# A three-layer forward pass: delta-rule solve steps placed by size, loads asked for in another order, a second block of expert rows by one-hot products

## Chip, core and metric

One core of a Trainium2 chip runs the whole pass as a single launch. The metric is the device time of one execution in microseconds; the median of several executions counts.

## The reference, cut to what matters

Three residual layers run one after another on x (2 x 512 tokens for the last, 512 wide): a cross attention with fp8-rounded projections, a gated delta rule, and a mixture of 8 experts of which each token takes 2.

```python
catq = _div_clamp_fp8(jnp.concatenate([core, xout], -1), proj_smooth)      # cross attention's end
y0 = jnp.einsum('bsi,oi->bso', catq, wproj) * (proj_in_scale * proj_w_scale)

qkv, z = x @ w_qkv, x @ w_z                                                # delta rule
q, k, v = split(silu(conv(qkv)))
A = where(strict, -(k_beta @ k.T) * decay, 0)                              # per chunk and head
attn = solve_triangular(eye - A, eye, lower=True, unit_diagonal=True)
v_c, k_cumdecay = attn @ v_beta, attn @ (k_beta * exp(g))
def step(state, inp):                                                      # scan over chunks
    v_new = v_i - kcd_i @ state
    o_i = q_i * exp(g_i) @ state + where(lower, q_i @ k_i.T * d_i, 0) @ v_new
    state = state * exp(g_last) + (k_i * exp(g_last - g_i)).T @ v_new
out = (rmsnorm(o) * norm_w * silu(z)) @ w_out

top_w, top_e = top_k(softmax(x @ gate_w.T), 2)                             # experts
y = y + w_full[:, e] * ((silu(x @ w1[e].T) * (x @ w3[e].T)) @ w2[e].T)     # e = 0..7
x = x + layer(layernorm(x))                                                # each of the three
```

## The kernel before

The program is written for each engine by hand, with semaphores; each engine runs its list in order. TensorE (PE) multiplies in a form of three products: every 32-bit operand is split into a rounded high half (made on ScalarE, ACT) and a low half (the difference, made on VectorE, DVE, or on GpSimd, POOL), and high x high, low x high and high x low are summed (lines L103 to L105). SyncE's queue (SP) issues nearly all loads, in one order; a wait on SP holds every load behind it.

**Start (s1 functions, 0 to 60 us).** Four tiles of x are normalized and turned on PE (L447), scaled on ACT (quantize_x0_ac, L295), rounded to fp8 on DVE (to L219) and multiplied (project_pe, L437 and L438) by twelve weight blocks. The first weight is scaled and split in two halves by first_weight_ac (L309, L312); later ones by L318 and L326; POOL makes the low halves (L409). A weight's buffer is loaded again after its low half is made.

**Output projection (s4 functions, 1797 to 1863).** Eight lots j = 0 to 7. Each needs one weight load pw_load(j) with its high half (split_proj_ac, L1316) and low half (split_proj_dv, L1412), and two cat tiles: cat_load(u) on SP, scaling on ACT (L1309), rounding on DVE (quantize_cat_dv, to L1407). PE multiplies at L1343.

**Delta rule (s5 functions, 1863 to 2395).** A list stage_order() holds the steps of all engines in one order. First come 96 positions s; at each, PE multiplies one 512-wide block of w_qkv or w_z ("mm", L103 to L105, with weights wr loaded into three buffers at L1691, high half wqh at L1805 on ACT, low half wql at L2053 on DVE or L1960 on POOL), and the block of an earlier position goes through the convolution (L1869 on ACT, L2109 on DVE), silu (L1832) and transposes (L1987). In bursts of four positions out of nine, "build" makes a chunk's q and k products (L2011, from qk loaded back from memory at L1715) and the decayed coupling at (from the gates gb, L1713; DVE lines L2125 and L2130). core_load(m) asks for qk and gb together, after at_out and kq_done of the former user of the buffer. The triangular solve of a system (8 chunks of all heads at once) is 31 steps k = 31 to 1 on DVE, each a product and a sum over k x (32 - k) columns (L2142, L2145); "system" loads the matrix and the step k = 31 clears zz (L2135), after the former solution has been stored in z_d. There are four systems. Then come the core's 32 positions t (p0 to p3: products with the state, L2025, L2040, L2047, DVE's cv L2152, a last scaling p3 on ACT for n < OUT_AC and on DVE for others), with the builds 16 to 31 and the solves 1 to 3 between them.

**Experts (s8 functions, 2490 to the end).** Logits are made (L2530), the top two picked on DVE (route_dv), positions counted by products with constant tiles, and the tokens' rows scattered by POOL to xs_d by expert (L2469, eight indirect transfers), so that each of NBLK blocks of 128 rows has one expert. Block 0's rows are made on PE by products with a one-hot tile "chosen" (first_rows_pe, L2538); other blocks' rows are loaded by xs_load (L2412) and turned on PE (xs_turn_pe, L2512). Each block has two halves u, each with three weight chunks: w1 and w3 (up_pe) and w2 (down_pe). A chunk is loaded by SP (L2441, six buffers), rounded on ACT (L2577) and its low half made on DVE (L2635). SP waits for the blocks' experts before the sixth load, and asks for block 3's rows before the eleventh; that xs_load waits until the rows of block 1 are turned and POOL has read block 1's rows (row_keep_po, L2449).

## Time and profile before

| | |
|---|---|
| time, median of 3 runs | 2803.39 us (2802.55 to 2803.71) |
| profiled execution | 2804.3 us, of which the span is 2802.5 |
| busy share of the span | PE 95%, DVE 66%, ACT 57%, POOL 18% |
| granted clock of PE, mean over the span | 0.981 of full |

An engine's busy time counts its instructions, not its waits. The span is the time from the first to the last instruction of one profiled execution; all times of rows are from its start. A wait is put down to the semaphore that came last. PEclk is the share of full speed that PE was granted; its two levels are 1.2 and 2.4 GHz, so 0.50 is the lower one.

### The profile page before, as it was taken

To read this page: it belongs to the slowest core of one execution; us is meant where nothing else is said; L and a number is where in the kernel's file an instruction comes from. 1 tells how busy PE (TensorE), PEld (TensorE's weight loads), DVE (VectorE), ACT (ScalarE), POOL (GpSimd) and SP (SyncE) were. 2 spreads that over 40 slices of the span, in tenths; PEclk is the share of its full clock that TensorE was granted. 3 is DMA by queue.
4 is the path that set the end of the run, shared out by engine and by line. 5 is a ranking of instruction groups with operands and counts; after the bars stand their busy time and mean duration, and the time that the engine had idled before them with its cause. 6 is when DMAs were issued, how large, how long until landed. Compare 5 with 4: busy or idle time off the path is not lost.

```text
span 2802.5 us, 39442 instructions
## 1 busy us (share of the span) xinstructions
PE 2653.7 (95%) x13682; PEld 2204.4 (79%) x13682; DVE 1862.9 (66%) x4746; ACT 1597.0 (57%) x3020; POOL 505.2 (18%) x428
## 2 busy tenths in 40 slices
PE   6889999999999999999999999989998888998999
PEld 5678787887887887887887878868876778777887
DVE  7847648548557557466476386668658776668997
ACT  7946436436435445345354364446776676956776
POOL 4402002002012011011020020014442332012111
PEclk9989999999999999999999999999999999999999
DMA  3442012022021031030130121436666542549996
GB/s 124 136 126 82 10 56 90 15 73 68 20 83 54 24 103 30 24 101 18 40 96 10 54 81 45 168 102 164 168 184 177 137 110 67 184 176 364 374 371 230
DMA packets 255061, 317.90 MB, mean 113 GB/s; under 512 B 128712, under 2 KB 166216, under 8 KB 241808
## 3 DMA queue, kind: packets, MB, share of 16 engines
q1 hardware_dynamic: 251392, 310.03, 35.2%
q0 software_dynamic: 3040, 5.08, 0.7%
q8 instruction: 111, 1.82, 0.3%
q14 instruction: 86, 0.70, 0.1%
q10 hardware_dynamic: 432, 0.27, 0.0%
HBM read 274.22 MB, written 46.98 MB: 115 GB/s over the span
## 4 chain that ended last, share of the span: by engine, by line
PE 75%; DVE 10%; ACT 5%; DMA 3%; issue 3%; SPq 2%; POOL 2%; POOLq 0%; DVEq 0%; ACTq 0%
PE ps L103 20%; PE ps L105 20%; PE ps L104 20%; PE ps L873 3%; PE ps L829 3%; PE ps L901 2%; DVE lnw L2142 1%; PE ps L854 1%; DVE zz L2145 1%; PE ps L894 1%; DVE cv L2109 1%; DMA ca<-cat_d 1%; PE ps L1987 1%; PE ps L579 1%; ACT qn L380 1%
## 5 line engine op out<-in xcount | busy, mean ns | idle before, releaser
L1243 POOL TENSOR_TENSOR lnw<-lnw,half 128x8 f32<-128x8 f32 x88 | 144.4, 1641 | 1217.5 <-DVE lnw L963 1217.5
L103 PE MATMUL ps<-whf,cth 128*128 128x512 f32 (+1 forms) x832 | 336.3, 404 | 1.7 <-ACT kn L1116 1.7
L103 PE MATMUL ps<-cnh,pth 128*128 128x512 f32 (+1 forms) x832 | 329.9, 397 | 6.5 <-issue 6.5
L105 PE MATMUL ps<-whf,ctl 128*128 128x512 f32 (+1 forms) x832 | 326.1, 392 | 0.0
L104 PE MATMUL ps<-wlf,cth 128*128 128x512 f32 (+1 forms) x832 | 325.1, 391 | 0.0
L104 PE MATMUL ps<-cnl,pth 128*128 128x512 f32 (+1 forms) x832 | 324.9, 391 | 0.0
L105 PE MATMUL ps<-cnh,ptl 128*128 128x512 f32 (+1 forms) x832 | 324.5, 390 | 0.0
L2635 DVE TENSOR_TENSOR ml<-mr,mh 128x2048 fp32r<-128x2048 f32 x90 | 203.3, 2287 | 27.0 <-ACT mh L2577 27.0
L1154 ACT ACTIVATE pr<-ps,sm 128x1601 f32<-128x1601 f32 x56 | 89.6, 1600 | 206.1 <-DVE sm L1016 206.1
L1179 ACT ACTIVATE xo<-ps 128x128 f32<-128x128 f32 x64 | 17.7, 277 | 311.7 <-PE ps L901 311.7
L1035 DVE TENSOR_TENSOR ptl<-ps,pth 128x512 fp32r<-128x512 f32 (+1 forms) x256 | 139.0, 585 | 78.8 <-ACT pth L1166 78.4
L958 DVE BATCH_NORM_STATS2 lnw<-ps 128x6 f32<-128x128 f32 (+1 forms) x832 | 175.7, 284 | 17.4 <-PE ps L105 17.4
L103 PEld LDWEIGHTS ps<-cnh,pth 128*128 128x128 f32 (+1 forms) x832 | 156.3, 188 | 38.7 <-ACT kn L1116 8.0
L105 PEld LDWEIGHTS ps<-whf,ctl 128*128 128x128 f32 (+1 forms) x832 | 153.1, 184 | 37.6
L105 PEld LDWEIGHTS ps<-cnh,ptl 128*128 128x128 f32 (+1 forms) x832 | 156.2, 188 | 33.3
L104 PEld LDWEIGHTS ps<-cnl,pth 128*128 128x128 f32 (+1 forms) x832 | 156.6, 188 | 30.8
L103 PEld LDWEIGHTS ps<-whf,cth 128*128 128x128 f32 (+1 forms) x832 | 153.6, 185 | 34.4 <-issue 3.4
L104 PEld LDWEIGHTS ps<-wlf,cth 128*128 128x128 f32 (+1 forms) x832 | 153.8, 185 | 31.7
L103 PE MATMUL ps<-xh,wqh 128*128 128x512 f32 x384 | 162.1, 422 | 12.6 <-DVE wql L2053 11.3
L2109 DVE SCALAR_TENSOR_TENSOR cv<-ps,cw,cv 128x504 f32<-128x504 f32 (+2 forms) x192 | 140.9, 734 | 38.8 <-ACT cv L1869 34.2
L2577 ACT ACTIVATE mh<-mr 128x2048 fp32r<-128x2048 f32 x90 | 165.8, 1918 | 0.0
L1128 ACT ACTIVATE kq<-ps,vec 128x512 f32<-128x512 f32 (+1 forms) x208 | 146.5, 757 | 16.7 <-PE ps L829 16.7
(349 smaller groups left out, 6380.4 us busy)
## 6 DMA issues: line engine op xcount, KB each, us to landing
mr<-in_moe SPq DMA_DIRECT2D x90, 1024.0 KB, 7.0
ctr<-in_ctxt SPq DMA_DIRECT2D x96, 256.0 KB, 3.0
pr<-in_ctxn SPq DMA_DIRECT2D x96, 256.0 KB
wv<-in_wv SPq DMA_DIRECT2D x64, 256.0 KB, 2.8
wr<-in_wqkv SPq DMA_DIRECT2D x64, 256.0 KB, 2.9
wvf<-in_wattn SPq DMA_DIRECT2D x11, 1024.0 KB, 4.9
ca<-cat_d SPq DMA_DIRECT2D x16, 512.0 KB, 3.9
qk_d<-cv SPq DMA_DIRECT2D x32, 256.0 KB, 3.3
```

The source lines that it names most:

```text
L103: pe.matmul(dst, lh, rh, start=first, stop=False)
L104: pe.matmul(dst, lh, rl, start=False, stop=False)
L105: return pe.matmul(dst, ll, rh, start=False, stop=last)
L829: f = pe.transpose(bank(4 + p)[:, 128 * g:128 * g + w], src[0:w, 4 * p + g, :], ident[0:w, 0:w])
L958: t = vs(dv.bn_stats(bns[0:w, s, g, :], src[:, 128 * g:128 * g + 128]))
L1035: dv.tensor_tensor(ptl[0:n, 4 * w:4 * w + q, :], src, pth[0:n, 4 * w:4 * w + q, :].bitcast(fp32), ALU.subtract).then_inc(p_low, 1)
L1128: ac.activation(kf[:, 4 * p:4 * p + 4, o:o + w], bank(4 + p).rearrange("p (g t) -> p g t", g=4)[:, :, 0:w], ACT.Identity, scale=vec[:, 30: ...
L1154: ac.activation(pr[:, s, :], ps[:, 0:SC], ACT.Exp, scale=SCALE, bias=nb[:, s:s + 1], accum_out=rsum[:, s:s + 1]).then_inc(p_exp, 1)
L1243: po.tensor_tensor(rs[0:w, s, :], nv[0:w, s, :], half[0:w, 0:8], ALU.pow).then_inc(kx_rs, 1)
L2109: f = dv.scalar_tensor_tensor(dst[:, :, j:64], src[:, :, 0:64 - j], cw[:, 4 * c + 3 - j:4 * c + 4 - j], dst[:, :, j:64], ALU.mult, ALU.add)
L2577: ac.activation(mh[:, q % 6, :], mr[:, q % RAW, :], ACT.Copy).then_inc(mo_high.sem, 1)
L2635: dv.tensor_tensor(ml[:, q % 6, :], mr[:, q % RAW, :], mh[:, q % 6, :].bitcast(fp32), ALU.subtract).then_inc(mo_low.sem, 1)
```

## The change

- Start: ACT's first_weight_ac(ac, 1) and its wait go behind all of the input scalings of the first weight; PE runs 14 products of the identity with itself before the first projection.
- Output projection: SP asks for cat tiles 9, 10 and 11 earlier among the weight loads; ACT and DVE split weights earlier in their lists.
- Delta rule: core_load becomes qk_load, which waits only for kq_done and is asked for at the second and fourth position of a burst, and gate_load, which keeps its place; bursts move by one position. A solve's steps are handed out by a budget of 180 + k (32 - k) for a step, over s = 63 to 82 for system 0; system 1 is asked for at s = 84 instead of 78 and its steps run from 88, 18 of them before the core and 13 in it. Fetches of the solution are spread over s = 92 to 96. In the core the third solve starts at t = 15 instead of 14, OUT_AC is 20 instead of 11, and squares are asked for from t = 4 on.
- Experts: 9 more products of the identity after the logits; block 1's rows come from one-hot products (second_rows_dv, first_rows_pe(pe, 1)) after the first up product, and no longer from xs_load and xs_turn_pe. xs_load of that block stays, for POOL.

The diff, with unchanged lines left out:

```diff
             for c in range(2):
...
-            ac.wait_ge(d_wb, 16)
-            first_weight_ac(ac, 1)
             for c in range(2, 4):
...
+            ac.wait_ge(d_wb, 16)
+            first_weight_ac(ac, 1)
             for c in range(4):
                 if c % 2 == 0:
...
             for j in range(1, 12):
...
+        def keep_busy_pe(pe, b, n):
+            for _ in range(n):
+                pe.matmul(bank(b)[:, 0:128], ident, ident, start=True, stop=True)
         def project_pe(pe, j):
...
                     if c % 2 == 1:
...
+            keep_busy_pe(pe, 0, 14)
...
             for j in range(12):
                 if j + 1 < 12:
...
                     if b == 7 and g == 7:
+                        cat_load(sp, 9)
...
         def s4_sp(sp):
-            cat_load(sp, 9)
...
+            cat_load(sp, 10)
...
-            cat_load(sp, 10)
+            cat_load(sp, 11)
+            pw_load(sp, 6)
...
-            cat_load(sp, 11)
-            pw_load(sp, 6)
...
+            split_proj_ac(ac, 4)
...
-            for j in range(4, 7):
+            for j in range(5, 8):
...
-                if j < 6:
-                    scale_cat_ac(ac, 2 * j + 4)
-                    scale_cat_ac(ac, 2 * j + 5)
-            split_proj_ac(ac, 7)
+                if j < 7:
+                    scale_cat_ac(ac, 2 * j + 2)
+                    scale_cat_ac(ac, 2 * j + 3)
...
         def s4_pe(pe):
             for j in range(8):
...
         def s4_dv(dv):
...
-            split_proj_dv(dv, 2)
...
-            split_proj_dv(dv, 3)
-            quantize_cat_dv(dv, 10)
-            quantize_cat_dv(dv, 11)
-            for j in range(4, 8):
+            for j in range(2, 8):
...
-                if j < 6:
-                    quantize_cat_dv(dv, 2 * j + 4)
-                    quantize_cat_dv(dv, 2 * j + 5)
+                if 4 <= j < 7:
+                    quantize_cat_dv(dv, 2 * j + 2)
+                    quantize_cat_dv(dv, 2 * j + 3)
...
-        OUT_AC = 11
+        OUT_AC = 20
...
             def solving(i):
                 for k in range(31, 0, -1):
...
-                yield "solved", i, 0
...
             def building(n):
...
             def some(steps, n):
-                for _ in range(n):
-                    if (step := next(steps, None)) is not None:
-                        yield step
+                while n > 0 and (step := next(steps, None)) is not None:
+                    yield step
+                    n -= 180 + step[2] * (32 - step[2])
...
             for s in range(NPOS + 5):
...
                 if s == 38:
...
-                burst, r = divmod(s - 41, 9)
+                burst, r = divmod(s - 42, 9)
                 if 0 <= burst < 4:
                     if r < 4:
...
                         if r % 2:
...
-                if s == 58:
+                if s == 60:
...
-                if s == 78:
+                if 63 <= s < 83:
+                    yield from some(steps, 170 if burst < 4 and 4 <= r < 8 else 800)
+                if s == 83:
...
+                if s == 84:
+                    yield "solved", 0, 0
...
-                if s >= 61 and s != 79 and s != 80:
-                    yield from some(steps, 2 if s < 78 else 1 + s % 2)
-                if s == 88:
-                    for p in range(3):
-                        yield "fetch", p, 0
-                    for p in range(2):
-                        yield "fetch_coupling", p, 0
+                if 88 <= s < NPOS:
+                    yield from some(steps, 700)
+                if s >= 92:
+                    if s < 95:
+                        yield "fetch", s - 92, 0
+                    elif s < 97:
+                        yield "fetch_coupling", s - 95, 0
...
             for t in range(36):
                 if t < 32:
...
-                yield from some(steps, 2)
+                yield from some(steps, 400 if t < 3 else 700)
                 if 0 <= t - 1 < 32:
...
                 for _ in range(2 if t < 3 else 1):
...
                 if 0 <= t - 2 < 32:
...
-                yield from some(steps, 3)
+                yield from some(steps, 400 if t < 3 else 800 if t < 15 else 1000)
                 if 0 <= t - 3 < 32:
...
-                if t in (5, 13, 21):
+                if t in (4, 14, 22):
...
-                    solved_to = (5, 13, 21).index(t) + 1
-                if t in (6, 14):
+                    solved_to = (4, 14, 22).index(t) + 1
+                    yield "solved", solved_to, 0
+                if t in (6, 15):
...
-                if t in (5, 13):
+                if t in (5, 14):
...
                 if t >= 2 and t % 2 == 0 and t // 2 + 1 < 16:
...
-                if t >= 13:
-                    for _ in range(2):
-                        if squares <= t - 4 and squares < 28:
-                            yield "square", squares, 0
-                            squares += 1
-                            if squares % 2 == 0:
-                                yield "rms", squares // 2 - 1, 0
+                if squares <= t - 4 and squares < 28:
+                    yield "square", squares, 0
+                    squares += 1
+                    if squares % 2 == 0:
+                        yield "rms", squares // 2 - 1, 0
                 if t in (20, 28, 31, 33):
...
         def qk_of(n):
...
-        def core_load(sp, m):
-            f, over = 2 * (m % 2), m >= 8 and m % 4 >= 2
+        def core_former(m):
+            return 2 * m - 2 if m < 10 else 2 * m - 6
+        def core_over(m):
+            return m >= 8 and m % 4 >= 2
+        def qk_load(sp, m):
+            f = 2 * (m % 2)
             if m in (10, 11):
...
             elif m >= 2:
-                former = 2 * m - 2 if m < 10 else 2 * m - 6
-                sp.wait_ge(*at_out.at(former))
-                sp.wait_ge(*kq_done.at(former))
+                sp.wait_ge(*kq_done.at(core_former(m)))
+            sp.dma_start((qk2 if core_over(m) else qk)[:, f:f + 2, :, :].rearrange("p f a t -> p (f a) t"),
+                         qk_d[m // 4, :, 8 * (m % 4):8 * (m % 4) + 8, :]).then_inc(d_qk[m % 4], 16)
+        def gate_load(sp, m):
+            f = 2 * (m % 2)
+            if m in (10, 11):
+                sp.wait_ge(qkv_done, NPOS)
+            elif m >= 2:
+                sp.wait_ge(*at_out.at(core_former(m)))
             for b in range(2):
-                sp.dma_start((gb2 if over else gb)[64 * b:64 * b + 64, f:f + 2, :, :, :].rearrange("p f h a t -> p (f h) a t"),
+                sp.dma_start((gb2 if core_over(m) else gb)[64 * b:64 * b + 64, f:f + 2, :, :, :].rearrange("p f h a t -> p (f h) a t"),
...
-            sp.dma_start((qk2 if over else qk)[:, f:f + 2, :, :].rearrange("p f a t -> p (f a) t"),
-                         qk_d[m // 4, :, 8 * (m % 4):8 * (m % 4) + 8, :]).then_inc(d_qk[m % 4], 16)
...
         def coupling_store(sp, n):
...
                 if step == "mm":
                     if i + 5 < NPOS:
...
-                    burst, r = divmod(i - 42, 9)
+                    burst, r = divmod(i - 43, 9)
+                    if 0 <= burst < 4 and r in (1, 3):
+                        qk_load(sp, 2 * burst + 2 + r // 2)
                     if 0 <= burst < 4 and 4 <= r < 8:
...
                         if r % 2:
-                            core_load(sp, 2 * burst + 2 + (r - 4) // 2)
+                            gate_load(sp, 2 * burst + 2 + (r - 4) // 2)
                 elif step == "evict" and gate_of(i - 1) is not None:
...
                 elif step == "turn" and i < 32:
                     for q in range(3):
...
                     for q in range(2):
-                        core_load(sp, q)
+                        qk_load(sp, q)
+                        gate_load(sp, q)
                 elif step == "load" and 10 <= i < 16:
-                    core_load(sp, i)
+                    qk_load(sp, i)
+                    gate_load(sp, i)
                 elif step == "second" and i >= 16:
...
                 elif step == "system":
...
-        chosen = sb8("chosen", [128, 4, 128])
+        chosen = sb8("chosen", [128, 2, 4, 128])
+        pos1 = sb8("pos1", [128, 4, 2])
...
             if k == 0:
+                pe.wait_ge(*xT_high.at(j + 1))
...
             if u >= 2:
                 if k == 0:
...
         def xs_turn_pe(pe, j):
...
-            if j > 0:
-                pe.wait_ge(*xT_low.at(j))
+            pe.wait_ge(*xT_low.at(j))
             for c in range(4):
...
-        def first_rows_pe(pe):
-            pe.wait_ge(*picked.at(4))
+        def first_rows_pe(pe, j):
+            pe.wait_ge(*picked.at(4 * j + 4))
+            if j == 1:
+                pe.wait_ge(*xT_high.at(1))
+                pe.wait_ge(*xT_low.at(1))
             for c in range(4):
                 for i in range(4):
-                    f = pe.matmul(bank(7)[:, 128 * c:128 * c + 128], xn[:, i, 128 * c:128 * c + 128], chosen[:, i, :],
+                    f = pe.matmul(bank(7)[:, 128 * c:128 * c + 128], xn[:, i, 128 * c:128 * c + 128], chosen[:, j, i, :],
...
                 if i > 0:
...
+            keep_busy_pe(pe, 3, 9)
...
-            first_rows_pe(pe)
+            first_rows_pe(pe, 0)
             for u in range(NU + 2):
                 if u == 2:
...
-                    xs_turn_pe(pe, 1)
                 if u < NU:
...
+                if u == 0:
+                    first_rows_pe(pe, 1)
                 if 1 <= u <= NU and u != 2:
...
                 if u % 2 == 1 and 3 <= u < NU - 1:
...
                 if u == 2:
...
-                    xT_high_ac(ac, 1)
                 if u < NU:
...
                 if 1 <= u <= NU and u != 2:
                 for q in range(max(3 * u + 2, 4), 3 * u + 5):
                     if q < 3 * NU:
...
+                if u == 0:
+                    xT_high_ac(ac, 1)
...
         def chunk_low_dv(dv, q):
             if q < 3 * NU:
...
             for i in range(4):
-                dv.tensor_scalar(chosen[:, i, :], rt[:, 272 + NBLK:400 + NBLK], first[:, i:i + 1], None,
+                dv.tensor_scalar(chosen[:, 0, i, :], rt[:, 272 + NBLK:400 + NBLK], first[:, i:i + 1], None,
...
+            t_pos = vs(dv.tensor_scalar(pos1[:, :, :], posf[:, :, :], -127.0, None, ALU.add))
...
+            return t_pos
+        def second_rows_dv(dv, t_pos):
+            count = rt[:, 272 + NBLK:400 + NBLK]
+            dv.wait_ge(dv_step, t_pos)
+            for i in range(4):
+                t = vs(dv.tensor_scalar(chosen[:, 1, i, :], count, pos1[:, i, 0:1], None, ALU.is_equal))
+            for i in range(4):
+                dv.wait_ge(dv_step, t - 3 + i)
+                dv.scalar_tensor_tensor(chosen[:, 1, i, :], count, pos1[:, i, 1:2], chosen[:, 1, i, :],
+                                        ALU.is_equal, ALU.add).then_inc(picked.sem, 1)
...
         def row_weight_dv(dv, j):
...
         def s8_dv(dv):
-            route_dv(dv)
+            t_pos = route_dv(dv)
...
+            second_rows_dv(dv, t_pos)
...
             for u in range(NU + 2):
                 if u == 2:
...
-                    xT_low_dv(dv, 1)
                 elif 1 <= u <= NU:
...
                 if u % 2 == 1 and 3 <= u < NU - 1:
                 if u % 2 == 1 and u >= 3:
...
+                if u == 0:
+                    xT_low_dv(dv, 1)
                 if u < NU:
...
```

## Rows read from the trace of the kernel before

**Rows 1.** Windows: us, then busy us by engine, PEclk, DMA share, GB/s.
```profile
1797.00:1863.00 66.00, 60.73 (x272) 49.28 (x271) 42.87 (x57) 23.97 (x28) 1.85 (x2) 1.00 0.55 189
...
2030.00:2220.00 190.00, 168.84 (x737) 135.56 (x735) 135.54 (x256) 126.88 (x294) 60.92 (x63) 0.94 0.61 166
2220.00:2395.00 175.00, 146.89 (x1115) 138.50 (x1116) 119.25 (x268) 125.41 (x447) 59.76 (x64) 0.94 0.43 105
...
2490.00:2545.00 55.00, 41.34 (x203) 34.81 (x202) 37.29 (x75) 23.58 (x25) 20.71 (x21) 0.81 0.63 245
2545.00:2790.00 245.00, 245.00 (x1138) 199.72 (x1136) 224.52 (x164) 189.89 (x162) 40.49 (x37) 1.00 0.94 356
```

**Rows 2.** Timeline of ACT, 11 to 36: start, duration, [idle before <-releaser].
```profile
13.26 1.32 ACT L309 ACTIVATE wvf<-wvf,vec 128x512 f32<-128x512 f32 x2
...
15.53 0.89 ACT L295 ACTIVATE yb<-lnT,rsc 128x256 bf16<-128x256 f32 x2
...
34.97 1.34 ACT L318 ACTIVATE wvf<-wvf,vec 128x512 f32<-128x512 f32 x2 [0.97 <-DMA wvf<-in_wattn]
```

**Rows 3.** Timeline of PE, 6 to 32: its first product.
```profile
21.00 0.77 PE L437 MATMUL ps<-whf,xq 128*128 128x512 f32 x1 [7.22 <-DVE xq L219]
```

**Rows 4.** Waits of PE, 1797 to 1863: total us, times, longest us.
```profile
PE ps L1343 <- DVE pwlA L1412: 4.1, 2, 3.0
```

**Rows 5.** Timeline of ACT, 1800 to 1826.
```profile
1824.10 1.33 ACT L1309 ACTIVATE yb<-ca,rsc 128x512 bf16<-128x512 f32 x2 [8.64 <-DMA ca<-cat_d]
```

**Rows 6.** Waits of PE, 2030 to 2220.
```profile
PE ps L103 <- DVE wql L2053: 11.3, 3, 4.2
PE ps L2011 <- DMA qk<-qk_d: 5.1, 2, 3.2
```

**Rows 7.** Windows, the stretch that begins with the wait for qk.
```profile
2045.00:2062.00 17.00, 16.80 (x66) 13.78 (x67) 3.57 (x5) 10.99 (x27) 9.01 (x11) 0.81 0.63 181
```

**Rows 8.** Waits of DVE, 2160 to 2185.
```profile
DVE zz L2135 <- DMA z_d<-zz: 4.6, 1, 4.6
DVE lnw L2142 <- DMA cv<-at_d: 4.2, 1, 4.2
```

**Rows 9.** Line L2142, half of a solve step, 2060 to 2130: ns min/median/max.
```profile
L2142 DVE TENSOR_TENSOR lnw<-cv,zz x18: 213/400/1306, 2092.5 to 2129.3; 128x252 f32<-128x252 f32 x2, 128x255 f32<-128x255 f32 x2, 128x31 f32<-128x31 f32 x1, 128x60 f32<-128x60 f32 x1
```

**Rows 10.** Windows of the core.
```profile
2226.10:2231.40 5.30, 5.30 (x17) 4.58 (x18) 0.93 (x5) 2.05 (x5) 0.00 (x0) 0.50 0.43 159
2231.40:2248.00 16.60, 14.64 (x104) 13.32 (x103) 13.21 (x21) 14.82 (x36) 14.43 (x19) 0.98 0.56 140
...
2272.00:2309.00 37.00, 29.12 (x206) 26.93 (x206) 34.22 (x80) 22.82 (x73) 9.54 (x13) 0.91 0.20 49
2309.00:2355.00 46.00, 37.36 (x299) 35.60 (x299) 34.10 (x93) 31.70 (x164) 16.41 (x10) 0.96 0.39 95
```

**Rows 11.** Waits of PE, 2220 to 2395.
```profile
PE ps L2040 <- DVE cv L2152: 11.0, 8, 3.2
```

**Rows 12.** Line L2125, 2231 to 2251: ns min/median/max.
```profile
L2125 DVE TENSOR_TENSOR aqC<-gb,kqs x14: 405/668/860, 2233.1 to 2250.0; 64x256 f32<-64x256 f32 x14
```

**Rows 13.** Page, parts 5 and 6: experts' weights (mean ns; us to landing).
```profile
L2635 DVE TENSOR_TENSOR ml<-mr,mh 128x2048 fp32r<-128x2048 f32 x90 | 203.3, 2287 | 27.0 <-ACT mh L2577 27.0
...
L2577 ACT ACTIVATE mh<-mr 128x2048 fp32r<-128x2048 f32 x90 | 165.8, 1918 | 0.0
...
mr<-in_moe SPq DMA_DIRECT2D x90, 1024.0 KB, 7.0
```

**Rows 14.** Timeline of PE, second block's rows and third block's first product.
```profile
2535.98 1.11 PE L2512 MATMUL ps<-cst,xs 128*128 128x128 f32 x4 [5.58 <-DMA xs<-xs_d]
...
2555.45 0.39 PE L103 MATMUL ps<-mh,xTh 128*128 128x512 f32 x1
```

**Rows 15.** Timeline of POOL, then of SP's queue, 2500 to 2560.
```profile
2537.00 0.21 POOL L2449 TENSOR_TENSOR wmul<-xs,mine 128x8 f32<-128x8 f32 x1
...
2537.82 13.77 SPq L2441 DMA_DIRECT2D mr<-in_moe  x6
```

## The prediction

> **What bounds the kernel now.** I read the windows of busy time by stretch first, since the share of the whole span says little: TensorE (PE) is gapless over most of it, so time can only be won where PE stands still or runs at the lower of its two clock levels (1.2 instead of 2.4 GHz). In each row [rows 1] PE's loss is the stretch's length less PE's busy time, plus length times (1 less the granted clock): 66.0 - 60.73 = 5.3 us in the output projection; 190 - 168.84 = 21.2 us idle and 190 x 0.06 = 11.4 us of clock in the later half of the delta rule's projections, 32.6 in all; 175 - 146.89 = 28.1 and 10.5 in its core; 55 - 41.34 = 13.7 and 10.4 at the experts' head. The clock also reads low while PE stands, so the second figure is a ceiling. From 2545 to 2790 PE is busy 245.00 of 245, so what is won before that reaches the end, as long as the experts' weights keep up. Next I read, for each lossy stretch, PE's waits, and then the waiting engine's own waits.
>
> **The change part by part.**
>
> *Start.* ACT's second pair of first weights, 2.27 us from 13.26 to 15.53 [rows 2], goes behind the last two input scalings, so VectorE (DVE) quantizes, and PE's first product (which stood 7.22 us behind DVE [rows 3]) starts, some 2.3 us sooner. But ACT then hangs on the fourth weight's transfer (idle until 34.97, released by a DMA [rows 2]), whose buffer comes free by GpSimd's (POOL's) split of the second weight, and that split starts only about 0.65 us sooner since it waits for the later of quantization and high half. I take -0.65 us, between 0 and -2.3. The 14 keep-busy products fill idle PE time ahead of a product that is ready later than they end: nothing, since PE's start doesn't set this stage; if that cover were gone they would cost some 0.2 to 0.4 us each.
>
> *Output projection.* PE's largest wait is 3.0 us for DVE's low half of a weight (L1412), two waits of 4.1 in that form [rows 4]. DVE was late because ACT sat 8.64 us for a cat tile [rows 5] that was queued on SP behind weight loads. The change asks for cat 9 to 11 one place sooner each, ahead of weights, and splits weights before it quantizes. Cat 9 is now issued before SP's wait for the last attention product; its own buffer is free by then, so the two weight loads queued behind aren't held. DVE's work per weight (a split and two quantizations) is then in time for all of PE's eight equal lots, and the whole 5.3 us [rows 1] goes. If one tile still lands late, about 1 us of it stays. Term: -5.3 (-3 to -5.3).
>
> *Delta rule, queries sooner.* Two waits of together 5.1 us are for qk [rows 6]. After the first PE runs at the lower level: granted clock 0.81 over 17 us, 3.2 us lost [rows 7]; for the shorter second I put 2. The loads now wait only for the former products (kq), not for DVE's at_out as well, and are asked for some four positions sooner, of about 3 us each (190 us hold some 60). Burst one position later costs nothing by itself, and I give back 1 us of 10.3 for something else being late: -9.3 (-5 to -10.3).
>
> *Delta rule, second system later.* At position 78 DVE is told to start the second triangular solve and stands 4.6 us for the store of the first and 4.2 us for the second matrix [rows 8]. Behind these waits are weight splits, and PE waits 4.2 us on wql, the longest of three waits of 11.3 [rows 6]. Now the system is asked for at 84 and its first step runs at 88; the two transfers have 12 us. With the tail at the lower clock (2.5 us, as above) and what stood ahead of it (0.6): -7.3 (-4 to -8).
>
> *Delta rule, steps by size.* The other two wql waits, 11.3 - 4.2 = 7.1 plus two tails of 2.5, come from DVE being full with the first solve. A step is two tensor operations; one took 213 to 1306 ns, median 400 [rows 9]. The same 31 steps are spread over positions 63 to 79, one each where a build needs DVE. They are not fewer: DVE is busy 135.5 of 190 us [rows 1], some 51 steps of 2 x 0.40 among it, so its other work fills (135.5 - 41) / 190, half of the time. In the 17 positions (PE at least 51 us, with builds 55) that is 27 us, the 31 steps add 25, and the builds' and the stretched operations some 10: DVE stays the bound by 7 to 9 of the 12.1 lost before. I take -5, between 0 and -12. Positions 88 to 95 carry 18 steps instead of 12: +1.
>
> *Core.* Of the second solve 13 steps (k = 13 to 1) slide from the convolution's tail into the core's first positions. They cost 13 x 2 x 0.36 = 9.3 us of DVE (sizes below and at the median of [rows 9]). In the tail the convolution's serial chain sets the time and DVE has room, so I count nothing back for their leaving (+0.5 for DVE's lag). In the core, two of them find room, as DVE works 0.93 of 5.30 us there; the other eleven, 7.7 us, meet a DVE that is busy 13.21 of 16.60 and a POOL busy 14.43 [rows 10]. PE follows DVE here: its largest wait of the phase is 11.0 us in eight for DVE's cv [rows 11]. Bounds: the 7.7 us less 3.4 of free time, and all of it with every operation doubled, 4 to 18; I take +8, near the undoubled sum, as later positions have free time again. Doubling is seen: one form of aqC took 405 to 860 ns while POOL was busy [rows 12]. The Trainium skill (SBUF — State Buffer, section Who interferes with whom) says that a vector instruction with two SBUF inputs and a GpSimd instruction that reads SBUF exclude each other for the whole instruction; the solve's operations have two such inputs, so this speaks against moving them under a busy POOL, and by it the term would be nearer to +18.
> Later, PE stands 37 - 29.12 = 7.9 us while DVE is busy 34.22 of 37, then 46 - 37.36 = 8.6 [rows 10]. Nine products (n = 11 to 19) go to ACT, which has 14 us free; each is a quarter of the 128x2048 subtraction at 2287 ns [rows 13], so 0.57, 5.1 us of DVE. The third solve starts one position later, the squares sooner on ACT. I take -6 (0 to -12). Delta rule together: -9.3 - 7.3 - 5 + 1 + 0.5 + 8 - 6 = -18.1.
>
> *Experts' head.* PE stood 5.58 us for the second block's rows [rows 14], after a scatter and a gather. They are now products with a one-hot tile: 16 more products on PE (some 4 us, an estimate: as many columns as four of the 512-wide ones in two passes and their weights), nine short DVE operations (about 2 us), one pair of rounding operations moved ahead. By itself this brings the second block's first product 9 us forward, with the clock's tail. What is late next is the weights: SP holds the eleventh load until POOL has read the second block's scattered rows at 2537.00 + 0.21, because xs_load of block 3 stands before it on the queue; six loads go out from 2537.82 [rows 15]. The change leaves that path. The load lands 7.0 us later, ACT rounds it in 1.92 and DVE subtracts in 2.29 [rows 13], so up_pe of block 2 can start at 2537.8 + 7.0 + 1.9 + 2.3 = 2549.0, against 2555.45 now [rows 14]: -6.4. My order of the steps before it has PE idle some 2 us there, as at the second qk load, and I add 1.4 for the lower clock: -5.0 (0 to -9). The nine keep-busy products may speed the first rows up, but the weights' path starts at DVE's positions and POOL's scatter, so at the end they return nothing.
>
> *Sum against the profiled execution:* 2804.3 - 0.65 - 5.3 - 18.1 - 5.0 = 2775.2. The median of the runs is 0.9 us below that execution; I forecast 2775.
>
> **The rivals.**
> (a) DVE stays the bound: spreading returns nothing and the core's first steps are doubled by POOL. For it, the DVE and POOL shares [rows 10] and the longest operations [rows 9, 12]; against it, the free DVE time behind. Sum: -0.65 - 5.3 - 9.3 - 7.3 + 0 + 1.5 + 18 - 5 - 5.0 = -13.1: 2791.
> (b) DVE keeps up everywhere: spreading returns 12, the opening costs 4 and the later part returns 10: -0.65 - 5.3 - 9.3 - 7.3 - 12 + 1.5 + 4 - 10 - 5.0 = -44.1: 2760. Against it: DVE's sum for the solve is unchanged.
> (c) The experts win nothing since the weights come no sooner and their slack was what hid them: 2775.2 + 5.0 = 2780. With it the fourteen and nine keep-busy products do not do what they say either; that is in my sum already.
> (d) Slower than before: the queries' loads, now ahead of weight loads on SP, wait there for kq. Place: positions 44 and 46, and the same of each later burst. If kq's products come more than the weights' three-buffer lead (some two positions, 6 us) later, PE waits for wqh and drops its clock: 8 loads x (3.5 + 2.5) = 48 us less the 29 won: 2823. It decides from 6 us on. Against it: the product awaited is issued a position earlier on PE, and SP runs ahead.
> (e) Nothing changes on the path: the gains of the delta rule turn up again as other waits of DVE, and only the small stages pay: 2804.3 - 6 + 2 = 2800.
>
> **How the numbers follow.** Forecast 0.52, (a) 0.18, (b) 0.15, (c) 0.06, (d) 0.04, (e) 0.05. The forecast's own range is 2766 to 2784. The range to hold 8 in 10 reaches to (a) and nearly to (b): 2762 to 2791; left out are half of (b), (d), (e) and the worse third of (a). About 0.2% (5.6 us) can be told from no change. Forecast, (b), (c) and nearly all of (a) lie beyond it; of (a) and (e) together 0.07 lies within; slower is (d) and a share of mishaps: 0.05. So faster 0.88, same 0.07, slower 0.05.
>
> **What the profile of the changed kernel would show.** Start: PE's first product near 18.7, and ACT's wait for the fourth weight only 0.65 earlier. Projection: no PE wait for L1412 or its successor. Delta rule: no PE wait for qk, no DVE wait for z_d or at_d near position 78 to 84; wql waits still there, near half their sum; PE idle between 2030 and 2220 near 11 us rather than 21. Core: the first five positions some 8 us longer, with DVE gapless; the stretch of the third solve shorter. Experts: no PE wait for xs, but an idle of about 2 us before block 2's first up product, its weight asked for by the same POOL row. The forecast is wrong if the opening of the core costs over 15 us, if the wql waits vanish, or if loads of weights replace qk as what PE waits for.

## The result, and the profile after

The changed kernel takes 2793.57 us (median of 11 runs, 2790.96 to 2801.19) against 2805.15 for the kernel before (2802.55 to 2807.72): the ratio is 0.9965, with a 95% interval from 0.9957 to 0.9973, which makes it some 10 us faster by the ratio and 11.6 by the medians, where 28 were forecast. The profiled execution took 2795.88, with a span of 2794.1: 8.4 us less than before.

Where the 8.4 us come from is read best from the starts of the same product in two traces. The table gives the start in the kernel before and, for each kernel, how much sooner (-) or later the same product begins there; a stage's worth is the difference of two lines. The columns beside "changed" are experiments, told below; where an experiment without a column is compared, its trace was read in the same way. Each column is one profiled execution, and these lay up to 6 us from the median of their kernel, so medians are given beside what the traces say.

| TensorE's product | before | changed | a1 | a2 | d1 | d2 | e2 |
|---|---|---|---|---|---|---|---|
| start, first turned key or query (L461) | 40.36 | -0.25 | +0.27 | +0.14 | -0.15 | -0.55 | -0.21 |
| output projection, first | 1797.19 | +0.09 | +0.68 | +1.29 | +0.33 | -0.40 | +1.35 |
| delta rule, position 0 | 1877.80 | -6.67 | -6.43 | -5.23 | -6.19 | -7.26 | -5.46 |
| position 42 | 2011.71 | -7.51 | -7.30 | -6.08 | -7.04 | -8.08 | -6.57 |
| position 60 | 2081.96 | -13.81 | -12.55 | -12.57 | -8.63 | -15.62 | -11.12 |
| position 78 | 2156.72 | -20.75 | -20.36 | -19.51 | -10.69 | -16.29 | -17.49 |
| position 84 | 2181.97 | -26.18 | -25.78 | -24.92 | -16.09 | -18.58 | -22.92 |
| position 95 | 2214.41 | -25.32 | -24.90 | -24.05 | -15.26 | -18.58 | -22.92 |
| core, position 0 | 2226.07 | -22.52 | -22.11 | -21.25 | -12.46 | -20.08 | -23.63 |
| core, position 6 | 2257.86 | -12.82 | -21.45 | -12.52 | -4.13 | -19.91 | -22.62 |
| core, position 10 | 2277.24 | -8.04 | -15.66 | -8.28 | +0.49 | -13.73 | -16.07 |
| core, position 31 | 2378.74 | -8.66 | -16.66 | -10.17 | -3.00 | -14.64 | -19.75 |
| experts, logits | 2496.62 | -8.65 | -16.55 | -10.04 | -2.84 | -14.43 | -19.70 |
| experts, block 3's first up product | 2573.51 | -8.43 | -16.92 | -14.86 | -5.04 | -12.07 | -21.08 |
| end | 2802.51 | -8.42 | -16.92 | -14.86 | -4.98 | -12.08 | -21.08 |

So by position 95 of the delta rule 25.3 us were won, very nearly the forecast 26.5 for everything up to there. Then 16.7 of them were lost again: 2.8 between position 95 and the core, 9.7 in the core's first six positions, 4.8 in the next four, 0.6 came back behind them, and the experts' head returned nothing (+0.2).

The windows of the changed kernel by stretch, with the columns of [rows 1]:

```profile
1797.00:1857.00 60.00, 59.98 (x273) 49.52 (x272) 42.75 (x57) 24.03 (x28) 2.39 (x2) 1.00 0.57 200
...
2025.00:2215.00 190.00, 169.81 (x794) 138.40 (x793) 143.13 (x261) 140.11 (x326) 70.33 (x74) 0.96 0.64 174
2215.00:2390.00 175.00, 140.71 (x1071) 131.65 (x1070) 116.02 (x263) 126.25 (x463) 53.92 (x54) 0.95 0.42 102
...
2485.00:2540.00 55.00, 50.99 (x281) 43.77 (x279) 40.79 (x78) 27.09 (x25) 21.29 (x20) 0.94 0.59 220
2540.00:2782.00 242.00, 237.29 (x1092) 193.48 (x1092) 219.68 (x161) 186.69 (x161) 35.44 (x37) 0.99 0.94 359
```

Against [rows 1] the projection's 5.3 us of standing PE are gone (59.98 of 60). The core's stretch is where PE stands longer, 175 - 140.71 = 34.3 us against 28.1. At the experts' head PE stands only 4 us instead of 13.7 (the nine products count as busy), but now 242 - 237.29 = 4.7 us behind it, where it was gapless.

The start, in PE's timeline, answers to [rows 3]:

```profile
13.70 4.84 PE L426 MATMUL ps<-cst 128*128 128x128 f32 x28
19.54 0.47 PE L442 MATMUL ps<-whf,xq 128*128 128x512 f32 x1 [1.00 <-DVE xq L219]
```

And in ACT's, to the last of [rows 2]:

```profile
34.72 1.95 ACT L318 ACTIVATE wvf<-wvf,vec 128x512 f32<-128x512 f32 x3 [4.85 <-DMA wvf<-in_wattn]
```

L426 are the products of the identity, and L442 is the L437 of before. PE's first product starts 1.5 us sooner and at the upper clock level (0.39 us for the products that follow, 0.63 before), and the stage still ends with ACT waiting for the fourth weight until 34.72 instead of 34.97: 0.25 us.

PE's waits in the delta rule's later projections, 2025 to 2205, answering to [rows 6]:

```profile
PE ps L103 <- DVE wql L2075: 8.0, 7, 1.8
PE ps L2009 <- ACT cv L1854: 7.7, 2, 5.4
PE ps L103 <- POOL wql L1982: 2.0, 1, 2.0
```

And in the core, 2203 to 2380, to [rows 11]:

```profile
PE ps L2062 <- DVE cv L2174: 16.9, 13, 3.9
PE ps L2047 <- DMA xt<-z_d: 9.5, 3, 5.2
```

The waits for qk are gone, the wql waits are 8.0 us in seven instead of 11.3 in three (the longest 1.8 us, not 4.2), and 7.7 us stand at the convolution's transposes (L2009), all of it in the tail. That last wait is not new: the kernel before stood 7.2 us there up to 2232, after the end of [rows 6]. In the core the wait for DVE's cv has grown from 11.0 to 16.9 us and the wait for xt from 3.8 to 9.5. (Line numbers are those of each kernel: L2075 is the L2053 of before, L2062 the L2040, L2047 the L2025.)

### The profile page after: what moved, and what is told of

The parts are those of the page before. It is cut to its first block, busy times and chain, and to the rows that moved or that the text cites. A ratio compares the mean times of both kernels' runs of the same rounds, so it can differ in the third digit from the quotient of the medians.

```text
span 2794.1 us, 39642 instructions
## 1 busy us (share of the span) xinstructions
PE 2655.2 (95%) x13756; PEld 2207.9 (79%) x13756; DVE 1866.9 (67%) x4746; ACT 1607.0 (58%) x3056; POOL 506.4 (18%) x428
## 4 chain that ended last, share of the span: by engine, by line
PE 77%; DVE 10%; ACT 6%; issue 3%; DMA 2%; POOL 1%; SPq 1%; POOLq 0%; DVEq 0%; ACTq 0%
PE ps L103 20%; PE ps L105 20%; PE ps L104 20%; PE ps L880 3%; PE ps L836 3%; PE ps L908 2%; DVE lnw L2164 2%; DVE zz L2167 1%; PE ps L861 1%; PE ps L901 1%; PE ps L1350 1%; PE ps L1349 1%; DVE cv L2131 1%; PE ps L2009 1%; PE ps L585 1%
## 5 line engine op out<-in xcount | busy, mean ns | idle before, releaser
L1186 ACT ACTIVATE xo<-ps 128x128 f32<-128x128 f32 x64 | 17.8, 278 | 312.7 <-PE ps L908 312.7
L104 PEld LDWEIGHTS ps<-wlf,cth 128*128 128x128 f32 (+1 forms) x832 | 153.8, 185 | 31.8
L1007 DVE TENSOR_TENSOR cnl<-pr,cnh 128x512 fp32r<-128x512 f32 (+1 forms) x104 | 71.9, 691 | 126.4 <-ACT cnh L1144 126.4
```

The costliest lines, as they stand in the source:

```text
L104: pe.matmul(dst, lh, rl, start=False, stop=False)
```

## The experiments

**a1: the second system's last 13 steps ahead of the core.**

```diff
+            yield from steps
             yield "back", 0, 0
             yield "load", 10, 0
```

> The changed kernel, but all steps of the second system that are left at the end of the projections (13) are issued before the core's first position, as one run. Between the core's first product and its seventh position the changed kernel took 41.4 us, the kernel before 31.8. Theory 1 (the steps sat on VectorE behind the builds, which wait for ScalarE, while VectorE stood 9.4 us idle just before): the 13 steps fall into that idle time, at their unstretched 9 us; the stretch goes back to about 31 to 33 us, the wait for xt of 5.2 us shrinks to about 2, and the whole is 8 to 10 us faster than the changed kernel: 2784. Rival (the steps are hidden anyway and the opening is long because of the builds and GpSimd): within 1 us of the changed kernel, 2793.

Measured: 2787.45 us (2777.1 to 2792.4), ratio to before 0.9936 (0.992 to 0.9952). Between core positions 0 and 6 the table has 9.7 us lost in the changed kernel and 0.7 here. It is so in every other trace: the five others that leave these steps in the core's opening (a2, a3, a4, a5, d1) lose 8.3 to 10.5 there, and the four others that don't (c2, d2, e1, e2) lose at most 1.0. In the changed kernel, DVE's largest wait from 2195 to 2240:

```profile
DVE aqC L2147 <- ACT gb L1907: 9.4, 1, 9.4
```

Its windows, up to the end of that wait and after it (columns of [rows 1]):

```profile
2200.80:2210.60 9.80, 8.16 (x38) 7.13 (x39) 0.43 (x2) 6.28 (x16) 1.58 (x3) 0.62 0.37 49
2210.60:2240.00 29.40, 21.97 (x148) 19.74 (x146) 27.40 (x53) 22.44 (x64) 17.52 (x23) 0.94 0.57 126
```

And the first half of its solve steps after the wait (ns min/median/max, as [rows 9]):

```profile
L2164 DVE TENSOR_TENSOR lnw<-cv,zz x12: 191/630/907, 2212.2 to 2236.2; 128x240 f32<-128x240 f32 x1, 128x231 f32<-128x231 f32 x1, 128x220 f32<-128x220 f32 x1, 128x207 f32<-128x207 f32 x1
```

The same two windows in a1:

```profile
2201.20:2211.00 9.80, 8.15 (x37) 7.09 (x38) 8.94 (x26) 6.29 (x16) 1.57 (x3) 0.61 0.40 56
2211.00:2236.00 25.00, 20.30 (x149) 18.55 (x147) 17.33 (x30) 22.72 (x67) 17.55 (x23) 1.00 0.82 172
```

And the same half of a1's thirteen steps:

```profile
L2165 DVE TENSOR_TENSOR lnw<-cv,zz x13: 220/358/620, 2200.8 to 2210.2; 128x247 f32<-128x247 f32 x1, 128x240 f32<-128x240 f32 x1, 128x231 f32<-128x231 f32 x1, 128x220 f32<-128x220 f32 x1
```

In the changed kernel DVE was busy 0.43 of 9.80 us just when the steps could have run: its list holds one step, then a build, whose operations wait 9.4 us for ACT (L1907), and twelve steps behind them. They ran later, where POOL is busy (17.52 of 29.40), at a median of 630 ns instead of 358. One operation of the same size in both traces, first in the changed kernel:

```profile
2219.99 0.91 DVE L2164 TENSOR_TENSOR lnw<-cv,zz 128x220 f32<-128x220 f32 x1
```

And in a1:

```profile
2203.46 0.39 DVE L2165 TENSOR_TENSOR lnw<-cv,zz 128x220 f32<-128x220 f32 x1
```

During the first POOL was busy all the time, during the second not at all. Where the changed kernel's operations met none of POOL's they took as long as in a1 (320 ns for 156 columns in both), and the twelve steps together took 12.7 us of DVE instead of 7.6. In a1 the thirteen fill that hole (8.94 of 9.80); counted from the core's first product, its builds come no more than 0.2 us later than in the kernel before, while in the changed kernel they come up to 10.3 us later. PE's longest wait for xt is 2.7 us instead of 5.2. Theory 1 holds in place, and in the traces in size (9.0 us there, 8.5 as a whole); by the medians the whole is 6.1 us, less than the 8 to 10 expected.

**a2: experts' weight loads ahead of the rows on SP's queue.**

```diff
-                if k == 0 and u % 2 == 0 and u >= 4 and u // 2 + 1 < NBLK:
-                    xs_load(sp, u // 2 + 1)
...
                 sp.dma_start(mr[:, q % RAW, :], weights).then_inc(d_mr[q % RAW], 16)
+                if k == 2 and u % 2 == 0 and u >= 2 and u // 2 + 2 < NBLK:
+                    xs_load(sp, u // 2 + 2)
```

> The changed kernel, but SyncE's queue asks for the fourth block's rows (and each later one's) after the block's three weight chunks instead of before them. Theory 1 (the eleventh chunk's load is held behind the wait for GpSimd's read of the scattered rows, and that alone makes TensorE idle 5.3 us and run its next 12 products at the lower clock): the load goes out some 9 us sooner, TensorE's wait before the third block goes, 5.3 + 2.4 = 7 to 8 us faster than the changed kernel, 2786. Rival (the weights' transfers are the bound from here on, with the DMA engines busy all the time): the gain comes back as a wait of ScalarE for a later chunk, at most 3 us, 2791.

The changed kernel at the experts' head, first POOL's timeline:

```profile
2529.76 2.35 POOL L2471 COPY token<-xs 128x1 int32<-128x1 int32 x1
2529.90 2.37 POOL L2472 TENSOR_TENSOR wmul<-xs,mine 128x8 f32<-128x8 f32 x1
```

DVE's at the same time:

```profile
2529.77 2.31 DVE L2664 TENSOR_TENSOR ml<-mr,mh 128x2048 fp32r<-128x2048 f32 x1 [1.00 <-ACT mh L2605]
```

SP's queue, which waits for the second of POOL's operations:

```profile
2532.34 0.33 SPq L2435 DMA_DIRECT2D xs<-xs_d  x1
2532.88 3.15 SPq L2464 DMA_DIRECT2D mr<-in_moe  x6
```

ACT's, where the weight is rounded:

```profile
2539.02 1.91 ACT L2605 ACTIVATE mh<-mr 128x2048 fp32r<-128x2048 f32 x1 [7.47 <-DMA mr<-in_moe]
```

And PE's, at the third block's first up product:

```profile
2544.71 0.77 PE L103 MATMUL ps<-mh,xTh 128*128 128x512 f32 x1 [5.29 <-DVE xTl L2678]
2545.28 0.63 PE L104 MATMUL ps<-ml,xTh 128*128 128x512 f32 x1
```

POOL's read of block 1's rows, two operations of 0.2 us before [rows 15], took 2.35 and 2.37, exactly while DVE subtracted 128x2048 (2.31). SP asks for block 3's rows and the next weights only behind it, at 2532.34 and 2532.88, ACT stands 7.47 us for that weight, and PE 5.29, after which its products take 0.63. (Blocks are counted from 0, so block 2 is the third.) SP's queue in a2:

```profile
2502.77 24.24 SPq L2462 DMA_DIRECT2D mr<-in_moe  x8
2532.89 0.33 SPq L2435 DMA_DIRECT2D xs<-xs_d  x1
```

And PE's waits there, 2485 to 2560:

```profile
PE ps L103 <- DVE xTl L2678: 1.5, 1, 1.5
...
PE ps L2535 <- DMA xs<-xs_d: 0.6, 1, 0.6
```

Eight loads instead of five go out ahead of the rows, and the 5.3 us are gone. From the logits to the end a2 wins 4.8 us where the changed kernel loses 0.2, 5.0 in all; the median is 2791.18 (2788.83 to 2793.85), 2.4 below the changed kernel's, with ranges that overlap. The other traces side with the smaller figure: in the eight with the old order on SP's queue PE stands 2.7 to 5.3 us before the third block's first up product, in the three with the new order (a2, e1, e2) not at all, and from the logits to the end the means of the two groups are 2.8 us apart. So the cause is as theory 1 had it, and the amount is the rival's, at most 3 us. What is late next is the third block's rows (0.6 us), and the selection came 1.5 us later behind the logits here. The rival's own reason, a wait of ACT for a later chunk, is not there.

**a3 and a4: ACT's share of the core as before.**

```diff
-        OUT_AC = 20
+        OUT_AC = 11
```

> The changed kernel with the last scaling of the core's positions 11 to 19 on VectorE again, as in the kernel before. Theory 1 (moving them to ScalarE is what makes TensorE wait for ScalarE in positions 6 to 14, 51.8 us against 46.9 before): 1 to 4 us faster than the changed kernel in that stretch, some of it lost in positions 14 to 24. Rival (VectorE is the bound there and needs the relief): 2 to 5 us slower than the changed kernel, 2796 to 2799.

```diff
-                if squares <= t - 4 and squares < 28:
+                if t >= 13:
+                    for _ in range(2):
+                        if squares <= t - 4 and squares < 28:
```

> The changed kernel with the squares of the core's outputs asked for from position 13 on, two at a time, as in the kernel before. Theory 1 (the squares from position 4 on take ScalarE's time while it is needed for the second half of each position, so positions 6 to 14 got 4.9 us longer): 2 to 5 us faster than the changed kernel in that stretch, and up to 2 us slower after it; 2790 to 2792. Rival (ScalarE has room, VectorE's solve is what is late): no difference in positions 6 to 14, within 1 us as a whole.

a3: 2795.49 us (2792.83 to 2801.19). From core position 0 to 31 it lost 12.5 us against before. The same stretch lost 13.9 in the changed kernel, but 11.1, 9.4 and 9.5 in a2, a5 and d1, whose core is the same code. Over the whole core the nine scalings thus make no difference that these traces can tell. Between positions 14 and 24, where they lie, they do: a3 took 48.3 us with DVE busy 36.4, the four traces of the same core 46.3 to 47.2 with DVE busy 31.1 to 31.8. So DVE was relieved of some 5 us, as forecast, and 1 to 2 of them came back. Theory 1 falls, and the rival (DVE needs the relief) is borne out in direction, at the low end of its size or below it. a4: 2793.48 us (2791.07 to 2799.63), and in its trace the core lost 18.0, from position 6 to 10 alone 7.8 against 4.8. Theory 1 (2 to 5 us faster in that stretch) falls. That trace is the slowest of a4's five executions and the median is the changed kernel's, as the rival had it, so whether asking for the squares sooner helps stays open.

**a5: without the products of the identity.**

```diff
-            keep_busy_pe(pe, 0, 14)
...
-            keep_busy_pe(pe, 3, 9)
```

> The changed kernel without the 14 and without the 9 products of the identity. Theory 1 (they lie beside other work in the start; in the experts' head they hold TensorE past the moment the selection is ready, so the scatter and with it the weights start later): in the start no difference at the end of the stage; in the experts' head the selection's first product about 1 us sooner, and since that path sets when the eleventh chunk is asked for, the end 1 us sooner. Rival (they keep the clock up and so pay): the first rows' 16 products take 5.9 us instead of 3.8 and the end comes 2 us later; the first projection runs 16 products at the lower clock and the stage ends 1 to 3 us later.

2789.82 us (2789.02 to 2792.64). In the start, PE's first products run at the lower level again (0.63 us), yet L461 begins 0.63 us sooner than before, so the 14 products bring nothing at the stage's end. The 16 products of the experts' first rows in PE's timeline, in the changed kernel:

```profile
2500.07 3.84 PE L2564 MATMUL ps<-chosen,xn 128*128 128x128 f32 x32 [1.19 <-DVE chosen L2737]
```

In a2, which has the nine products too:

```profile
2499.26 5.47 PE L2564 MATMUL ps<-chosen,xn 128*128 128x128 f32 x32 [1.30 <-DVE chosen L2737]
```

In a5, without them, after the selection's first product:

```profile
2495.58 0.61 PE L2576 MATMUL ps<-sel,rt 128*128 128x32 f32 x2 [3.78 <-DVE sel L2710]
...
2498.01 5.56 PE L2563 MATMUL ps<-chosen,xn 128*128 128x128 f32 x32 [0.90 <-DVE chosen L2735]
```

The nine products kept the rows at the upper level in the changed kernel's trace (3.84 us) but not in a2's (5.47), about as without them (5.56). The changed kernel's is the exception: the six other traces with these products have 5.46 to 6.74. In a5 the selection's product started 0.1 us later relative to the logits than before, in the changed kernel 1.0; but that delay is between 0.0 and 2.2 in the other traces with the same products, and 1.6 in e1 without them. That they cost the 1 us is thus not shown, only that they don't pay. The median is 3.7 us below the changed kernel's, more than the 1 us expected, and the traces don't say that it is these products that give it.

**c2: the third system's steps one position later,** on top of a1.

```diff
-                if t in (6, 15):
-                    steps = solving(2 if t == 6 else 3)
+                if t in (7, 15):
+                    steps = solving(2 if t == 7 else 3)
```

> The kernel that issues the second system's last 13 steps ahead of the core, with the third system's first step one position later (after position 7's first product instead of position 6's). Theory 1 (positions 6 to 10 are some 5.7 us longer than before because VectorE stands 7 us for the third system's matrix with the next position's sums queued behind): that wait shrinks by a position, 4 us or more, and the stretch by 3 to 5 us; 2781 to 2783 if the other kernel is at 2785.6. Rival (VectorE's amount of work or ScalarE's earlier squares set these positions): the wait shrinks but positions 10 to 14 take the time back, within 1 us.

DVE's wait in a1, at the third system's first step:

```profile
DVE lnw L2165 <- DMA cv<-at_d: 7.0, 1, 7.0
```

It was 3.4 us in the kernel before and 6.2 in the changed one; in c2 there is none. Between core positions 6 and 14 c2 loses 0.5 us against before where a1 loses 5.7; between 14 and 31 it gives 3.4 back where a1 wins 0.9. The wait was the cause of the longer positions, but most of the time (4.2 of the 5.2 us) comes back behind it, as the rival had it, only later. 2785.64 us (2777.39 to 2788.96), not to be told from a1.

**d1 and d2: the two changes of the projections undone, one each.**

```diff
-                    if 0 <= burst < 4 and r in (1, 3):
-                        qk_load(sp, 2 * burst + 2 + r // 2)
...
                             gate_load(sp, 2 * burst + 2 + (r - 4) // 2)
+                            qk_load(sp, 2 * burst + 2 + (r - 4) // 2)
```

> The changed kernel with the queries' loads asked for where the gates' loads are, as in the kernel before. The prediction's term for asking sooner was 9.3 us (5 to 10.3): the waits of TensorE for qk come back (some 5 us in two) and the lower clock behind them, 8 to 10 us slower than the changed kernel between positions 42 and 69. Rival (the loads are late no more since they wait for kq only, wherever they are asked for): within 2 us.

2801.48 us (2796.5 to 2805.31), ratio to before 0.9995 (0.9986 to 1.0005): with the queries' loads late again the changed kernel can't be told from the kernel before. From position 42 to 95 the changed kernel wins 17.8 us, d1 8.2: the queries' loads are worth 9.6 in these two traces and 7.9 by the medians. PE's waits in d1:

```profile
PE ps L2032 <- DMA qk<-qk_d: 8.8, 4, 3.3
PE ps L2008 <- ACT cv L1853: 8.1, 2, 5.8
```

The waits for qk are back. The rival falls: it matters when the loads are asked for.

```diff
-                if s == 60:
+                if s == 59:
                     yield "system", 0, 0
-                if 63 <= s < 83:
-                    yield from some(steps, 170 if burst < 4 and 4 <= r < 8 else 800)
-                if s == 83:
+                if s == 79:
                     yield from steps
-                if s == 84:
                     yield "solved", 0, 0
                     yield "system", 1, 0
                     steps = solving(1)
-                if 88 <= s < NPOS:
-                    yield from some(steps, 700)
+                if s >= 62 and s != 80 and s != 81:
+                    for _ in range(2 if s < 79 else 2 - s % 2):
+                        yield from some(steps, 1)
```

> The changed kernel with the solve's steps of the first two systems where the kernel before has them (one position later, as the bursts are): two a position from 62, the second system asked for at 79 and its steps on to the end of the convolutions. By the prediction's terms positions 60 to 95 get 12 us longer (7.3 for the waits at the second system's start, 5 for the places by size), and the core's opening about 9 us shorter, since hardly a step is left for it: some 3 us slower than the changed kernel. Rival (the places by size paid nothing, only the second system's start did): 7 us longer and 9 shorter, 2 us faster than the changed kernel.

2788.93 us (2785.09 to 2792.75), ratio to before 0.9944 (0.9928 to 0.9961). PE's waits in d2, 2025 to 2210:

```profile
PE ps L103 <- DVE wql L2073: 11.9, 4, 4.6
```

And DVE's, 2140 to 2180:

```profile
DVE zz L2155 <- DMA z_d<-zz: 6.1, 1, 6.1
```

The long wql wait (4.6 us) and DVE's wait for the stored solution are back.

From position 42 to 95 d2 wins 10.5 us, so the solve's new places are worth 7.3: 6.3 between 60 and 78, 3.1 from 78 to 84, less 2.1 elsewhere. But between position 95 and core position 6 the changed kernel loses 12.5 us against the kernel before, while d2 wins 1.3. So as a whole the old places win: they leave the core's opening nearly free of steps. The total is on the rival's side (2 us faster than the changed kernel expected; 3.7 in the traces, 4.6 by the medians), its reason is not borne out: between 60 and 78, where the places by size differ, they did pay in the projections.

**e1 and e2: mended.** e1 is a1, a2 and the removal of the nine products together. e2 also has:

```diff
-                if 63 <= s < 83:
+                if 63 <= s < 81:
...
-                if s == 83:
+                if s == 81:
                     yield from steps
-                if s == 84:
                     yield "solved", 0, 0
...
-                if 88 <= s < NPOS:
-                    yield from some(steps, 700)
+                if 85 <= s < NPOS:
+                    yield from some(steps, 500)
```

> The changed kernel with three things mended together: the second system's last 13 steps ahead of the core, the experts' weight loads ahead of the fourth block's rows on SyncE's queue, and without the 9 products of the identity ahead of the experts. If the three places are independent their gains add: 8.5 for the first, 5 for the second, 0 to 2 for the third, so 2779 to 2781 against 2793.6 of the changed kernel. If the experts' gain is held by something that the core's gain shifts, 2784 to 2787.

> The kernel with the three places mended, with the second system also asked for three positions sooner (81) and its steps from position 85 on, two a position, so that VectorE has 8 instead of 13 left at the end of the projections. The changed kernel lost 2.8 us between position 95 and the core's first product against the kernel before, and 0.9 between 84 and 95, which I put down to VectorE's lag from 18 steps in 8 positions: if so, 2 to 4 us faster than the other kernel of this call, 2776 to 2778. Rival (the lag comes from the steps' amount, and four more steps in the projections only lengthen them): as fast or up to 2 us slower.

e1: 2784.82 us (2780.85 to 2790.68), ratio 0.9933 (0.9919 to 0.9947). In its trace core positions 0 to 6 lose 0.4 and the experts win 3.8, 13 us better than the changed kernel in these two places; its whole is 10.3 better. The median is 8.8 us below the changed kernel's, about the sum of a1's 6.1 and a2's 2.4, so the gains add; they are smaller than expected, and the time lies in the range named for the case that they would not add (2784 to 2787). e2: 2778.54 us (2777.07 to 2783.83), ratio 0.9914 (0.99 to 0.9928), the lowest median of all. It is 6.3 us below e1's where 2 to 4 were expected; the two traces, of which e2's is one of its two slowest executions, differ by 2.4. From position 84 to the core's first it wins 0.7 us where the changed kernel and e1 lose 3.7, which fits the expectation that the steps crowded into the last positions hold up the tail; between 60 and 84 it wins 0.6 less. What PE waits for at the experts' head in e2:

```profile
PE ps L2535 <- DMA xs<-xs_d: 2.3, 1, 2.3
```

That is the scatter's path again, now for the third block.

## Why the prediction missed

In the traces the change won 8.4 us instead of 29.1, so 20.6 are missing. By the prediction's terms the core's later part accounts for 10.2 of them, the experts for 5.2, the core's opening, with DVE's lag ahead of it, for 4.0, and the rest (1.2) nearly cancels. None of the three signs that were named for a wrong forecast came: the opening cost less than 15 us, wql waits remained, and weight loads did not take the place of qk. The miss lay mostly where no sign had been set.

- *Start* (-0.65): 0.25 at the stage's end, nothing by 1797. Right in cause, too large in size: ACT's weight transfer hides PE's sooner start.
- *Output projection* (-5.3): 6.4 us from its first to its last product. Right, and a little more than PE's idle time.
- *Queries sooner* (-9.3): d1 measured 9.6, 7.9 by the medians. Right.
- *Second system later and steps by size* (-7.3 and -5, +1): d2 measured 7.3 together instead of 11.3. The second system's start was put too high: the stretch from 78 to 84 gave 3.1 of 7.3, the one from 60 to 78, put down to the places by size, 6.3 where 5 were forecast. d2 undoes both at once, so this split by place is a reading of its trace.
- *Core: the thirteen steps.* This step failed. I counted nothing back for their leaving the tail, and let two find room in the first position because DVE was busy 0.93 of 5.30 there. That was the right idle time read as room for anything: DVE's list is in order, and behind one step stood a build that waited for ACT until the hole was over. The kernel before had run these steps ahead of that wait, from 2213.6 to 2227.2, and DVE stood 6.0 us in it. With +0.5 and +8 I had 8.5; measured were 2.8 and 9.7, 12.5, inside the bounds but for another reason than the sum. The operations did stretch, by 630 / 358 = 1.8 at the median; the +18 end wasn't reached. The Trainium skill's rule (SBUF — State Buffer, section Who interferes with whom), that a vector instruction with two SBUF inputs and a GpSimd instruction that reads SBUF exclude each other, agrees with that stretch.
- *Core, later* (-6): this step failed most, with +4.2 from position 6 on: 4.8 lost from 6 to 14, 2.3 won from 14 to 24, 1.6 lost from 24 to 31. In the first of these DVE waits 6.2 us for the third system's matrix, 3.4 before (c2). It is a wait of the same kind that the change had removed from the second system, and I put it at nothing. In the second, the nine scalings moved to ACT did free DVE of some 5 us, but I took freed DVE time for won PE time, and only 1 to 2 us were (a3). In the third PE has no gap, but runs position 24 at the lower level (granted clock 0.70 from 2343.3 to 2349.0) after 2.5 us of waiting for xt; in a2 it waited 2.6 us there and the clock stayed at 1.00. Why the rest of DVE's free time doesn't reach PE stays open: with the matrix's wait gone, c2 still loses 3.9 us from position 6 to 31.
- *Experts* (-5.0): +0.2, and from 2.1 won to 2.4 lost in the seven experiments with the same order on SP's queue. This step failed in its size: the mechanism was the one forecast, the queue behind POOL's row, but its price was off. I held POOL's path fixed: the pair of operations took 2.2 us longer under DVE, the selection came 1.0 later, and between the weight's low half and PE stand DVE's hl and xTl operations, 1.3 us, which I left out. PE's wait was 5.3 and not 2, and with it all twelve products ran at the lower level.

Rival (a) came nearest (2791), by luck and not by its reason: the steps by size did pay, and the opening lost 9.7 rather than 18.

## To carry to other kernels

Idle time of an engine is room only for work that stands in its list ahead of what it waits for: before moving steps to a later place, read which instruction ends the idle time, and on which side of it the moved steps will stand. When a schedule is eased at one place, price the same budget where the rest of the work lands; a single line that puts the remaining steps ahead of the wait was worth 8.5 us in the traces, as much as the whole change, and 6.1 by the medians. Time freed on one engine is not time won on another: name the wait that it would shorten. And where a wait is predicted to move to a queue, list every instruction between the queue and the waiting engine, short ones too.

## What the runs showed of the hardware

GpSimd's two operations on 1 and 8 columns took 2.35 and 2.37 us instead of 0.18 and 0.20 while DVE ran one subtraction of 2.31 us: they stood for the whole of it. This agrees with what the Trainium skill's section named above says of vector operations with two SBUF inputs and GpSimd operations that read SBUF. Over the twelve traces 164 such operations began while DVE ran a subtraction of this form, and 154 of them ended 0.04 to 0.07 us behind it. Under DVE's hl, a subtraction of 0.69 us with one input in PSUM, the same two took their usual 0.18 and 0.20 us (2528.32 in the changed kernel). Products issued only to keep TensorE busy held the upper level for the next products at the start in all ten traces that have the 14 (some 0.39 us each, 0.63 without them), but ahead of the experts' first rows in one trace of eight (3.84 us; 5.46 to 6.74 in the others). The same core code took up to 4.5 us more or less from one trace to the next (9.4 to 13.9 us lost against the kernel before; 1.6 of it is the clock in position 24), while the output projection, from its first product to position 0, won 6.5 to 7.1 us in every trace.
